# Second attention of a two-layer kernel: scores from unsplit fp32 q and k, two heads on the two halves of the array's rows

## The chip, the cores and the metric

The kernel runs on one core of a Trainium2 chip. The core has five engines that run side by side and meet at semaphores: TensorE (PE; its weight loads are listed apart as PEld), VectorE (DVE), ScalarE (ACT), GpSimd (POOL) and SyncE (SP), which here only starts DMAs. The metric is the device time of one execution in microseconds (us); smaller is better.

## The reference

An input x of 4 batches of 512 tokens, 256 wide, goes through two residual layers. The change touches the attention inside the second:

```python
# layer 1: x = x + layernorm(attention_1(layernorm(x)))   16 query heads, 4 key heads, 128 wide, rotary
# layer 2: x = x + layernorm(block_2(layernorm(x)))
def attention(h, wq, wk, wv, wo):            # inside block_2: NH=32 query heads, NKV=8 key heads, D=64
    q = (h @ wq).reshape(b, s, NH, D).transpose(0, 2, 1, 3)
    k = ...; v = ...                         # each key head serves 4 query heads
    scores = jnp.einsum('bhqd,bhkd->bhqk', q, k) / jnp.sqrt(jnp.float32(D))
    attn = jax.nn.softmax(jnp.where(causal, scores, min), axis=-1)
    return (attn @ v, heads side by side) @ wo
# block_2: h = x + attention(rmsnorm(x)); h + moe(rmsnorm(h))   8 experts, 2 per token
```

## The kernel before

The program is one block in which each engine has its own instruction list, written out by hand. Its stages, in microseconds of the profile: norms and loads (0 to 60), first attention (to about 720), norms (to 760), second attention (to 1590), router, experts in 23 blocks, final norm.

**Steps and slots.** Each attention runs 16 steps: 4 batches times 4 groups. In the second attention a group is 8 query heads (four 128-row tiles of q, two heads in each) and 2 key heads (one tile of k, one of v). A step has 32 slots, and slot u works on unit u: the scores of one head for one block of 128 queries against the 128, 256, 384 or 512 keys that the causal mask allows. For every slot all engines walk the same table (`Phase.slots`, `slot`), and its order is the order of every instruction list:

- PE: the scores of unit u (`scores`) with the mask added by a bf16 matmul, then the transposes of the probabilities of unit u-6 (`turn`, LAG = 6), then the slot's events: a projection of a tile of the next step ("project": slots 0, 2, 9, 17, 21, 26), the transposes of v (slot 5), the values of a tile of heads ("values": slots 7, 15, 23, 31), half of the output product (slots 11 and 14).
- DVE: reciprocal of the row sums of unit u-2, row maximum of unit u (`maximum`), normalisation of unit u-2 (`normalise`).
- ACT: copy of the transposed probabilities of unit u-6 (`take_turned`), exponentials of unit u (`exponentials`), then the slot's copies out of PSUM and the high parts of the weights (`w_hi`, `wo_hi`).
- POOL: the low parts of the weights (`w_lo`, L539; `wo_lo`, L546), and per projected tile the splits of `take_projected`.

Score banks: N_SCORE = 4, so PE may start unit u when the exponentials of unit u-4 are done. Turn banks: 2.

**fp32 by parts.** A product of full precision is made in two ways. A plain fp32 matmul is one instruction in the code and two passes (each with its own weight load) in the trace. Where fp32r is used, an operand is split into a rounded high part and the rest, and each matmul is one pass. The second attention's scores go the second way: for a head of 64 rows, `q_hl` holds the high part of q in one half of the 128 rows and the low part in the other, `k_hi` and `k_lo` hold the parts of k twice, once in each half, so two matmuls over all 128 rows (L668) give all four products. fp32r matmuls are kept at least 256 columns wide (`wide`). The splits are made by POOL: for a tile of q four instructions over 64 rows by 512 (L507, L512), for the tile of k eight (L522, L529). For the first key tile and the first query tile DVE does them (`split_first_keys`, `split_first_queries`), ahead of `scaled(acc, x, inv1, ...)`, which prepares the residual (L1057).

The first attention takes its scores as plain fp32 matmuls (L662) from `qT` and `kT`. The values of the second attention (L693) are plain fp32 matmuls of 128 rows by 64 columns: two heads side by side on the two halves of the array's columns. All tiles of the projections pass through one PSUM bank, `x_bank`.

Of the kernel before, what the change touches and what calls it, by code (L numbers as in the profile page):

```python
# [52 lines left out]
def program(nc, x_in, cos_in, sin_in, wa_in, ba_in, oa_in,  # L53
            wb_in, ob_in, ln_in, gate_in, w1_in, w2_in, w3_in, out):
    with ExitStack() as ctx:
# [19 lines left out]
        second_keys = ExitStack()  # L75
        k_hi = sb("k_hi", [P, 2, 2, S], F32R, stack=second_keys)
        k_lo = sb("k_lo", [P, 2, 2, S], F32R, stack=second_keys)
        second_keys.close()

# [40 lines left out]
        both, first_only, second_only = ExitStack(), ExitStack(), ExitStack()  # L120
# [23 lines left out]


        q_hl = sb("q_hl", [P, 2 * QTILES, S], F32R, stack=second_only)
        second_only.close()
# [91 lines left out]
        class Phase:  # L239
# [63 lines left out]

            def two_before(self, s, event):
# [16 lines left out]
        SPLIT_BY_VECTOR = 2  # L321
# [134 lines left out]
        def _(pool):  # L456
# [28 lines left out]
            def attention(ph):  # L485
                c = ph.sems

                def take_projected(sp_, t, parity, i, x_number, number):

                    pool.wait_ge(c["x_bank_empty"], x_number + 1)  # L490
                    if ph.first:
                        pool.tensor_tensor(times_cos[:, i, :], projected[:, i, :], cosT[:, :], ALU.mult)\  # L492
                            .then_inc(c["cos_ready"], 1)
                        return

                    high_seen = number + 1 - SPLIT_BY_VECTOR
                    if isinstance(sp_, int) and number == SPLIT_BY_VECTOR:
                        pool.wait_ge(c["q_ready"], 1)  # L500
                    if t < T_K:
                        if not (isinstance(sp_, int) and sp_ == 0):
                            pool.wait_ge(c["scores_ready"], (sp_ - 1) * ph.units + (t + 1) * ph.group)
                        halves = (slice(0, D2), slice(D2, P))
                        for n in range(2):
                            part = projected[halves[n], i, :]
                            ins = pool.tensor_tensor(q_hl[halves[n], 2 * t + n, :], part,  # L507
                                                     ones[halves[n], 0:1].broadcast_to([D2, S]), ALU.mult)
                        ins.then_inc(c["high_ready"], 1)
                        pool.wait_ge(c["high_ready"], high_seen)  # L510
                        for n in range(2):
                            ins = pool.tensor_tensor(q_hl[halves[1 - n], 2 * t + n, :], projected[halves[n], i, :],  # L512
                                                     q_hl[halves[n], 2 * t + n, :].bitcast(F32), ALU.subtract)
                        ins.then_inc(c["q_ready"], 1)
                        pool.wait_ge(c["q_ready"], QTILES * sp_ + t + 1)
                        return
                    buf = parity
                    for kv in range(2):
                        rows = slice(kv * D2, (kv + 1) * D2)
                        for half in range(2):  # L520
                            part = projected[rows, i, :]
                            ins = pool.tensor_tensor(k_hi[half * D2:(half + 1) * D2, buf, kv, :], part,  # L522
                                                     ones[rows, 0:1].broadcast_to([D2, S]), ALU.mult)
                    ins.then_inc(c["high_ready"], 1)
                    pool.wait_ge(c["high_ready"], high_seen)
                    for kv in range(2):
                        rows = slice(kv * D2, (kv + 1) * D2)
                        for half in range(2):
                            ins = pool.tensor_tensor(k_lo[half * D2:(half + 1) * D2, buf, kv, :],  # L529
                                                     projected[rows, i, :], k_hi[rows, buf, kv, :].bitcast(F32),  # L530
                                                     ALU.subtract)
                    ins.then_inc(c["k_ready"], 1)
                    pool.wait_ge(c["k_ready"], sp_ + 1)
# [18 lines left out]
                for n, t in enumerate(FIRST_TILES):  # L552
                    if ph.first or n >= SPLIT_BY_VECTOR:
                        take_projected(0, t, 0, n % 2, n, n)
# [3 lines left out]
                def slot(s, parity, u, of):  # L558
                    for e in ph.slots.get(u, []):
# [3 lines left out]
                        if kinds["rotate"](e):  # L563
# [51 lines left out]
        def _(pe):  # L615
# [11 lines left out]
            def attention(ph):  # L627
# [22 lines left out]

                def scores(s, parity, u):

                    h, q = u // QT, Q_ORDER[u % QT]
                    w = (q + 1) * P
                    dst = score_bank[u % N_SCORE]
# [771 lines left out]
```

## Time and profile before

| what | before |
|---|---|
| median of 3 runs | 2189.21 us (2185.21 to 2191.98) |
| the profiled execution: time / span | 2189.01 us / 2187.3 us |
| one step of the second attention | 50.3 us, 16 of them |
| busy in one such step: PE, DVE, ACT, POOL | 47.3, 39.7, 36.9, 35.8 us |

A profile row gives start and duration in us, the engine, the line of the code, the operation, out<-in with shape, and how many instructions it merges; a bracket at the end is idle time of the engine before it and what ended that. A matmul's duration runs from its issue to a modelled end; matmuls are pipelined, so the spacing of starts, not the duration, tells what one costs. A window row gives the window and its length, then for PE, PEld, DVE, ACT and POOL the busy time and the instructions, then the granted TensorE clock as a share of 2.4 GHz, the DMA share and GB/s.

### The profile page before, as it was taken

Reading aid. Unit: us, or ns where it says so; the run is one execution under the profiler, and the core shown is the slowest. Engines: PE = TensorE matmul, PEld = TensorE weight load, DVE = VectorE, ACT = ScalarE, POOL = GpSimd, SP = SyncE. Lnnn points to the kernel's source line nnn. Section 1 sums busy time; section 2 is a strip of 40 time slices with the busy share of each in tenths; the row PEclk is TensorE's granted clock in tenths of the full one; section 3 lists DMA queues with packets and bytes.
Section 4 is the critical chain, followed back from the end, with each engine's and each line's share of the span. In section 5 each row is a group of like instructions: output and inputs, shape, how many; then the busy total and the mean of one; then the engine's idle time right before and its main releaser. Section 6 shows DMA issues by size and latency. Waiting matters only on the chain.

```text
span 2187.3 us, 38201 instructions
## 1 busy us (share of the span) xinstructions
PE 1850.9 (85%) x12142; PEld 1477.1 (68%) x12142; DVE 1711.9 (78%) x3811; ACT 1249.6 (57%) x3537; POOL 1193.8 (55%) x1230
## 2 busy tenths in 40 slices
PE   4899999989989379999999999999841999999980
PEld 3676676667666356776777666766641999999980
DVE  6878878888885797787777778777651999898975
ACT  3655555655655257777777777777711555555540
POOL 4424434433431077677677667767107766666655
PEclk8999999999999689999999999999965999999995
DMA  5100100100110100000100000000005555555523
GB/s 197 39 25 25 49 25 25 49 25 25 39 34 10 39 15 25 25 25 26 48 26 25 25 25 25 25 25 25 11 13 208 178 202 201 197 179 185 183 79 112
DMA packets 83765, 148.95 MB, mean 68 GB/s; under 512 B 4640, under 2 KB 60448, under 8 KB 83232
## 3 DMA queue, kind: packets, MB, share of 16 engines
q1 hardware_dynamic: 80544, 138.71, 18.6%
q0 software_dynamic: 3072, 8.39, 1.2%
q8 instruction: 77, 1.26, 0.2%
q14 instruction: 72, 0.59, 0.1%
HBM read 128.74 MB, written 18.35 MB: 67 GB/s over the span
## 4 chain that ended last, share of the span: by engine, by line
PE 58%; DVE 21%; ACT 8%; issue 7%; POOL 4%; DMA 1%; SPq 0%; DVEq 0%; POOLq 0%; ACTq 0%
PE bank L678 7%; PE bank L693 7%; PE bank L688 5%; PE bank L668 5%; PE bank L662 4%; DVE gated_lo L1333 4%; DVE w_lo L1317 3%; PE bank L707 3%; PE bank L637 3%; PE bank L708 3%; PE bank L709 3%; PE bank L638 3%; PE bank L639 3%; PE bank L785 3%; DVE negmax L1113 3%
## 5 line engine op out<-in xcount | busy, mean ns | idle before, releaser
L906 ACT ACTIVATE probs<-bank,negmax 128x128 f32<-128x128 f32 (+3 forms) x768 | 412.3, 537 | 216.2 <-DVE negmax L1113 206.0
L1113 DVE TENSOR_REDUCE negmax<-bank 128x1 f32<-128x128 f32 (+3 forms) x768 | 364.3, 475 | 153.6 <-PE bank L670 152.9
L1125 DVE TENSOR_SCALAR probs<-probs,rinv 128x128 f32<-128x128 f32 (+3 forms) x768 | 482.0, 628 | 0.1
L917 ACT ACTIVATE probsT<-bank 128x128 f32<-128x128 f32 (+3 forms) x768 | 342.9, 447 | 241.6 <-PE bank L678 238.1
L678 PE MATMUL bank<-identity,probs 128*128 128x128 f32 x1920 | 342.8, 277 | 57.9 <-ACT probsT L917 38.3
L492 POOL TENSOR_TENSOR times_cos<-projected,cosT 128x512 f32<-128x512 f32 x80 | 112.7, 1409 | 335.0 <-ACT projected L889 335.0
L678 PEld LDWEIGHTS bank<-identity,probs 128*128 128x128 f32 x1920 | 207.2, 141 | 116.9 <-DVE probs L1125 65.5
L507 POOL TENSOR_TENSOR q_hl<-projected,ones 64x512 fp32r<-64x512 f32 x126 | 135.2, 1073 | 174.9 <-issue 130.2
L539 POOL TENSOR_TENSOR w_lo<-w_qkv,w_hi 128x256 fp32r<-128x256 f32 x200 | 170.9, 854 | 88.9 <-ACT w_hi L864 77.8
L785 PE MATMUL bank<-slot_hi,w_hi 128*128 128x256 f32 x736 | 210.7, 286 | 2.0 <-DVE slot_lo L1308 2.0
L786 PE MATMUL bank<-slot_lo,w_hi 128*128 128x256 f32 x736 | 209.0, 284 | 0.0
L787 PE MATMUL bank<-slot_hi,w_lo 128*128 128x256 f32 x736 | 208.9, 284 | 0.0
L668 PE MATMUL bank<-k_hi,q_hl 128*128 128x256 f32 (+2 forms) x512 | 200.3, 391 | 0.0
L637 PE MATMUL bank<-hT_hi,w_hi 128*128 128x512 f32 x384 | 173.4, 452 | 26.6 <-ACT projected L891 9.9
L707 PE MATMUL bank<-wo_hi,oT_hi 128*128 128x256 f32 x512 | 153.8, 300 | 39.6 <-ACT projected L889 34.7
L662 PE MATMUL bank<-kT,qT 128*128 128x128 f32 (+3 forms) x512 | 182.1, 438 | 0.0
L670 PE MATMUL bank<-causal_b,identity_b 128*128 128x128 bf16 x768 | 174.1, 227 | 0.0
L512 POOL TENSOR_TENSOR q_hl<-projected,q_hl 64x512 fp32r<-64x512 f32 x126 | 163.9, 1301 | 8.6
L668 PE MATMUL bank<-k_lo,q_hl 128*128 128x256 f32 (+2 forms) x512 | 165.0, 322 | 0.0
L906 ACT ACTIVATION_READ_ACCUMULATOR probs<-bank,negmax 128x1 f32 x768 | 162.3, 211 | 0.0
L994 ACT ACTIVATE rectified<-bank 128x256 f32<-128x256 f32 x184 | 70.3, 382 | 158.5 <-PE bank L787 156.9
L693 PE MATMUL bank<-probsT,v 128*64 128x512 f32 (+3 forms) x1024 | 152.0, 439 | 7.9 <-ACT v L898 6.6
(164 smaller groups left out, 5141.2 us busy)
## 6 DMA issues: line engine op xcount, KB each, us to landing
w_even<-w_in_dram SPq DMA_DIRECT2D x36, 1024.0 KB, 7.0
w_odd<-w_in_dram SPq DMA_DIRECT2D x33, 1024.0 KB, 7.1
w_qkv<-wa_in_dram SPq DMA_DIRECT2D x17, 768.0 KB, 4.4
w_qkv<-wb_in_dram SPq DMA_DIRECT2D x17, 768.0 KB, 4.4
w_o<-oa_in_dram SPq DMA_DIRECT2D x16, 512.0 KB, 3.7
w_o<-ob_in_dram SPq DMA_DIRECT2D x16, 512.0 KB, 4.1
slot_tok<-slot_rows SPq DMA_DIRECT2D x23, 256.0 KB, 9.5
slot_results<-result SPq DMA_DIRECT2D x23, 256.0 KB, 2.2
```

Source lines behind the costliest of these rows:

```text
L637: pe.matmul(x_bank[:, :], w_hi[:, k, cols], hT_hi[:, k, rows], start=(k == 0), stop=False)
L662: pe.matmul(dst[:, 0:w], qT[:, h, q * P:w], kT[:, parity, 0:w], start=True, stop=False)
L668: pe.matmul(dst[:, 0:wide], q_hl[:, h, q * P:w], part[:, parity, kv, 0:wide], start=(n == 0), stop=False)
L678: mm = pe.transpose(turn_bank[u % N_TURN][:, k * P:(k + 1) * P], probs[:, u % N_PROB, k * P:(k + 1) * P], identity[:, :])
L693: mm = pe.matmul(o_bank[i * D2:(i + 1) * D2, k * P:S], v[:, parity, k, kv * D2:(kv + 1) * D2], probsT[:, j % 2, i, k, k * P:S], start=(k = ...
L707: pe.matmul(half, oT_hi[:, j, rows], wo_hi[:, j, :], start=(j == 0), stop=False)
L785: pe.matmul(half, w13_hi[:, n, k, cols], slot_hi[:, par, k, :], start=(k == 0), stop=False)
L786: pe.matmul(half, w13_hi[:, n, k, cols], slot_lo[:, par, k, :], start=False, stop=False)
L906: act.activation(probs[:, i, 0:w], score_bank[u % N_SCORE][:, 0:w], ACT.Exp, bias=negmax[:, i:i + 1], accum_out=rowsum[:, i:i + 1])\
L917: act.activation(probsT[:, j % 2, i, 0:q + 1, q * P:(q + 1) * P], turn_bank[u % N_TURN][:, 0:(q + 1) * P].rearrange("p (k n) -> p k n", n= ...
L1113: dve.tensor_reduce(negmax[:, i:i + 1], score_bank[u % N_SCORE][:, 0:(Q_ORDER[u % QT] + 1) * P], AX_X, ALU.max, negate=True).then_inc(c["m ...
L1125: dve.tensor_scalar(probs[:, i, 0:w], probs[:, i, 0:w], rinv[:, i:i + 1], None, ALU.mult)\
```

## The change

The scores of the second attention are made from `qT` and `kT`, unsplit, by plain fp32 matmuls of 64 rows. The columns of wq (and the rows of wo) are put in another order on the host, so that a tile of q holds a head of the first key head in rows 0 to 63 and a head of the second in rows 64 to 127, which is where `kT` has these key heads. Two units, one for each half, are computed at every even slot; a head pair's units come as 128, 128, 256, 256, 512, 512, 384, 384 keys (before, a head's four units came as 128, 256, 512, 384).

- ACT copies the projections straight into `qT` and `kT`; PE waits for that copy (`x_bank_empty`) where it waited for the split.
- `take_projected` on POOL and the two first splits on DVE are gone in the second attention; `w_lo` and `wo_lo` stay.
- A pair waits for the exponentials of unit u-3 (both of its banks), where unit u waited for those of unit u-4.
- The matmuls of the values take the half of v that belongs to the half of the pair. Everything else has its place in the table as before.

```diff
+            def queries_of(self, u):
+
+                return (Q_ORDER[u % QT], 0) if self.first else (Q_ORDER[u % self.group // 2], u % 2)
...
-                    if u % ph.group == 0:
-                        pe.wait_ge(c["q_ready"], QTILES * s + u // ph.group + 1)
-                    if u == 0:
-                        pe.wait_ge(c["k_ready"], s + 1)
-                    pe.wait_ge(c["probs_ready"], s * ph.units + u + 1)
...
-                        kv, wide = h // 4, max(w, 2 * P)
-                        for n, part in enumerate((k_hi, k_lo)):
-                            pe.matmul(dst[:, 0:wide], q_hl[:, h, q * P:w], part[:, parity, kv, 0:wide],
-                                      start=(n == 0), stop=False)
...
+                    elif u % 2 == 0:
+                        pe.wait_ge(c["probs_ready"], s * ph.units + u + 2)
+                        for i in range(2):
+                            rows = slice(i * D2, (i + 1) * D2)
+                            pe.matmul(score_bank[(u + i) % N_SCORE][:, 0:w], qT[rows, h, q * P:w],
+                                      kT[rows, parity, 0:w], start=True, stop=False)
+                        for i in range(2):
+                            mask(u + i)
...
-                            kv = j // 2
...
-                                               v[:, parity, k, kv * D2:(kv + 1) * D2],
+                                               v[:, parity, k, i * D2:(i + 1) * D2],
...
+                    elif t == T_K:
+                        dst = kT[:, sp_ % 2, :]
                     else:
-                        dst = projected[:, i, :]
+                        dst = qT[:, t, :]
+                        before = ("scores_ready", (sp_ - 1) * ph.units + (t + 1) * ph.group) if sp_ else (None, 0)
...
-                    split_first_keys()
-                    split_first_queries()
                     scaled(acc, x, inv1, shifts=norm_shift)
```

On PE, in slots 30 and 31 of a step: `k_hi`, `q_hl` and `kT`, `qT` feed the scores, `causal_b` the mask, `identity,probs` are transposes. Before:

```order
L668 MATMUL bank2<-k_hi,q_hl 128x512
L668 MATMUL bank2<-k_lo,q_hl 128x512
L670 MATMUL bank2<-causal_b,identity_b 128x128
L678 MATMUL bank4<-identity,probs 128x128
L668 MATMUL bank3<-k_hi,q_hl 128x384
L668 MATMUL bank3<-k_lo,q_hl 128x384
L670 MATMUL bank3<-causal_b,identity_b 128x128
L678 MATMUL bank5<-identity,probs 128x128 x2
L693 MATMUL bank6<-probsT,v 64x512 x2
```

and after, from slot 30 to the first pair of the next step:

```order
L638 MATMUL bank2<-kT,qT 128x384
L638 MATMUL bank3<-kT,qT 128x384
L616 MATMUL bank2<-causal_b,identity_b 128x128
L616 MATMUL bank3<-causal_b,identity_b 128x128
L648 MATMUL bank4<-identity,probs 128x128
L648 MATMUL bank5<-identity,probs 128x128
L662 MATMUL bank6<-probsT,v 64x512 x2
L662 MATMUL bank6<-probsT,v 64x384 x2
L662 MATMUL bank6<-probsT,v 64x256 x2
L662 MATMUL bank6<-probsT,v 64x128 x2
L638 MATMUL bank0<-kT,qT 128x128
L638 MATMUL bank1<-kT,qT 128x128
```

Two matmuls, mask and transposes of one unit have become two matmuls (one for each half of the rows) for two units, both masks, and then the transposes of two units. On POOL, in one step of the second attention, before:

```order
L522 TENSOR_TENSOR k_hi<-projected,ones 64x512 x4
L529 TENSOR_TENSOR k_lo<-projected,k_hi 64x512 x4
L539 TENSOR_TENSOR w_lo<-w_qkv,w_hi 128x2x128
L507 TENSOR_TENSOR q_hl<-projected,ones 64x512 x2
L512 TENSOR_TENSOR q_hl<-projected,q_hl 64x512 x2
L539 TENSOR_TENSOR w_lo<-w_qkv,w_hi 128x2x128
```

and after, over two and a half steps:

```order
L502 TENSOR_TENSOR w_lo<-w_qkv,w_hi 128x2x128 x5
L509 TENSOR_TENSOR wo_lo<-w_o,wo_hi 128x256
L502 TENSOR_TENSOR w_lo<-w_qkv,w_hi 128x2x128
L509 TENSOR_TENSOR wo_lo<-w_o,wo_hi 128x256 x3
L502 TENSOR_TENSOR w_lo<-w_qkv,w_hi 128x2x128 x5
```

The splits of q and k between the weights' low parts are gone. On DVE, where the second attention starts (`hT_lo` ends the turning of the rows, `acc<-x` is the residual, `negmax` the first row maximum), before:

```order
L1173 SCALAR_TENSOR_TENSOR hT_lo<-bank7,ln_w,hT_hi 128x512
L1139 CAST k_hi<-projected 64x512 x4
L1143 TENSOR_TENSOR k_lo<-projected,k_hi 64x512 x4
L1152 CAST q_hl<-projected 64x512 x2
L1156 TENSOR_TENSOR q_hl<-projected,q_hl 64x512 x2
L1057 TENSOR_SCALAR acc<-x,inv1,norm_shift 128x256 x16
L1113 TENSOR_REDUCE negmax<-bank0 128x1
```

and after:

```order
L1119 SCALAR_TENSOR_TENSOR hT_lo<-bank6,ln_w,hT_hi 128x512
L1119 SCALAR_TENSOR_TENSOR hT_lo<-bank7,ln_w,hT_hi 128x512
L1030 TENSOR_SCALAR acc<-x,inv1,norm_shift 128x256 x16
L1086 TENSOR_REDUCE negmax<-bank0 128x1
L1086 TENSOR_REDUCE negmax<-bank1 128x1
```

The residual now follows `hT_lo` directly and waits for no projection.

## Rows read from the trace of the kernel before

**Rows 1.** The page, first part: busy time, share of the span, instructions.

```profile
PE 1850.9 (85%) x12142; PEld 1477.1 (68%) x12142; DVE 1711.9 (78%) x3811; ACT 1249.6 (57%) x3537; POOL 1193.8 (55%) x1230
```

**Rows 2.** Chain that ended last, second attention: the same values, one step apart.

```profile
1063.83 2.30 PE bank L693 x16
...
1114.16 2.31 PE bank L693 x16
```

**Rows 3.** Busy time in one step of the second attention (columns: see above).

```profile
1064.00:1114.30 50.30, 47.26 (x330) 35.20 (x328) 39.67 (x103) 36.91 (x115) 35.77 (x35) 1.00 0.09 27
```

**Rows 4.** Timeline, PE: transposes or values that waited, slots 21, 29, 30, 6, 7.

```profile
1110.94 0.52 PE L678 MATMUL bank<-identity,probs 128*128 128x128 f32 x3 [0.45 <-ACT probsT L917]
...
1123.00 0.52 PE L678 MATMUL bank<-identity,probs 128*128 128x128 f32 x3 [1.19 <-DVE probs L1125]
...
1124.35 0.30 PE L678 MATMUL bank<-identity,probs 128*128 128x128 f32 x1 [0.29 <-ACT probsT L917]
...
1136.50 0.30 PE L678 MATMUL bank<-identity,probs 128*128 128x128 f32 x1 [0.66 <-ACT probsT L917]
...
1138.08 1.08 PE L693 MATMUL bank<-probsT,v 128*64 128x512 f32 x4 [0.44 <-ACT v L898]
```

**Rows 5.** Timeline, PE: scores 512 keys wide, then 256 wide after transposes.

```profile
1107.97 0.40 PE L668 MATMUL bank<-k_hi,q_hl 128*128 128x512 f32 x1
...
1108.45 0.23 PE L670 MATMUL bank<-causal_b,identity_b 128*128 128x128 bf16 x1
...
1109.05 0.39 PE L678 MATMUL bank<-identity,probs 128*128 128x128 f32 x2
...
1109.51 0.23 PE L670 MATMUL bank<-causal_b,identity_b 128*128 128x128 bf16 x1
...
1109.58 0.61 PE L678 MATMUL bank<-identity,probs 128*128 128x128 f32 x4
```

**Rows 6.** Timeline, PE and weight loads: into, through and out of the values.

```profile
1102.58 0.27 PE L678 MATMUL bank<-identity,probs 128*128 128x128 f32 x1
1102.78 0.65 PE L693 MATMUL bank<-probsT,v 128*64 128x512 f32 x2
...
1103.26 0.14 PEld L693 LDWEIGHTS bank<-probsT,v 128*64 128x64 f32 x2 [0.29 <-issue]
...
1103.69 0.14 PEld L693 LDWEIGHTS bank<-probsT,v 128*64 128x64 f32 x2 [0.29 <-issue]
...
1104.87 0.28 PE L693 MATMUL bank<-probsT,v 128*64 128x128 f32 x2
...
1105.08 0.19 PEld L668 LDWEIGHTS bank<-k_hi,q_hl 128*128 128x128 f32 x1 [0.17 <-issue]
...
1105.43 0.23 PE L670 MATMUL bank<-causal_b,identity_b 128*128 128x128 bf16 x1
```

**Rows 7.** A POOL split of 12 steps, then DVE normalisations beside it and without.

```profile
L512 POOL TENSOR_TENSOR q_hl<-projected,q_hl 64x512 fp32r<-64x512 f32 x96 | 125.0, 1302 | 6.6
...
1117.09 2.71 POOL L512 TENSOR_TENSOR q_hl<-projected,q_hl 64x512 fp32r<-64x512 f32 x2
...
1117.21 1.45 DVE L1125 TENSOR_SCALAR probs<-probs,rinv 128x512 f32<-128x512 f32 x1
...
1122.45 0.47 DVE L1125 TENSOR_SCALAR probs<-probs,rinv 128x512 f32<-128x512 f32 x1
```

**Rows 8.** Timeline: the start of the second attention, DVE, PE and ACT.

```profile
747.91 5.26 DVE L1057 TENSOR_SCALAR htok<-x,scale,shift 128x256 f32<-128x256 f32 x16
...
769.20 14.28 DVE L1057 TENSOR_SCALAR acc<-x,inv,norm_shift 128x256 f32<-128x256 f32 x16
...
772.71 0.33 PE L670 MATMUL bank<-causal_b,identity_b 128*128 128x128 bf16 x1
...
774.35 1.28 ACT L906 ACT_TABLE_LOAD   x1
...
783.83 0.37 ACT L906 ACTIVATE probs<-bank,negmax 128x128 f32<-128x128 f32 x1 [8.20 <-DVE negmax L1113]
```

More of the change, by code:

```diff
@@ L302, in parity_of, with columns, x_after @@
                 return self.number_of(s if isinstance(s, int) else 2 - parity, event, "rotate") % 2
+            def queries_of(self, u):
+                return (Q_ORDER[u % QT], 0) if self.first else (Q_ORDER[u % self.group // 2], u % 2)
+            def columns(self, u):
+                return (self.queries_of(u)[0] + 1) * P
+            def x_after(self, s, t):
+                if s == 0 and t in FIRST_TILES:
+                    return FIRST_TILES.index(t) + 1
+                e = next(e for ev in self.slots.values() for e in ev if e[:2] == ("project", t))
+                return self.number_of(s - e[2], e, "x") + 1
             def two_before(self, s, event):
@@ L490, in take_projected @@
                     pool.wait_ge(c["x_bank_empty"], x_number + 1)
[L491 to L532, printed above, removed]
@@ L562, in slot @@
                             continue
-                        if kinds["rotate"](e):
+                        if ph.first and kinds["rotate"](e):
                             take_projected(s + d, arg, (parity + d) % 2, ph.parity_of(s, parity, e),
@@ L649, in turn_v, with mask @@
                     mm.then_inc(c["v_psum_ready"], 1)
+                def mask(u):
+                    q, w = ph.queries_of(u)[0], ph.columns(u)
+                    pe.matmul(score_bank[u % N_SCORE][:, q * P:w], identity_b[:, :], causal_b[:, :],
+                              start=False, stop=True).then_inc(c["scores_ready"], 1)
                 def scores(s, parity, u):
-                    h, q = u // QT, Q_ORDER[u % QT]
-                    w = (q + 1) * P
-                    dst = score_bank[u % N_SCORE]
+                    q, w, h = ph.queries_of(u)[0], ph.columns(u), u // ph.group
+                    if u == 0:
+                        pe.wait_ge(c["k_ready"], s + 1) if ph.first else pe.wait_ge(c["x_bank_empty"], ph.x_after(s, T_K))
@@ L661, in scores @@
                     if ph.first:
[L662 to L671 removed]
+                        pe.wait_ge(c["probs_ready"], s * ph.units + u + 1)
@@ new lines, in scores @@
+                        pe.matmul(score_bank[u % N_SCORE][:, 0:w], qT[:, h, q * P:w], kT[:, parity, 0:w],
+                                  start=True, stop=False)
+                        mask(u)
+                    elif u % 2 == 0:
[6 more added lines that the diff above has]
+                            mask(u + i)
@@ L901, in exponentials @@
                 def exponentials(s, u):
-                    w = (Q_ORDER[u % QT] + 1) * P
+                    w = ph.columns(u)
                     i = u % N_PROB
@@ L929, in attention @@
                 for n, t in enumerate(FIRST_TILES):
-                    before = ("k_ready", 1) if n == 2 else ("q_ready", max(n - 2, 0))
+                    before = (None, 0) if not ph.first else ("k_ready", 1) if n == 2 else ("q_ready", max(n - 2, 0))
                     take_projection(0, t, n % 2, n, before)
```

64 lines of the change are left out of this document (19 added, 45 removed).

## The prediction, made before the changed kernel had run

> **What bounds the kernel now.** I read the page first, and there the busy shares: PE leads with 85%, POOL has 55% [rows 1]. These are averages over stages, and the change lies in the second attention alone, so I went to the chain that ended last. In that stage it repeats itself, and the same values of two neighbouring steps stand 50.33 us apart [rows 2]. Sixteen such steps are 805 us, and what the change is worth is decided inside one of them, times 16. The window of one step shows PE busy 47.3 of 50.3 us at the full granted clock (1.00, the level of 2.4 GHz), DVE 39.7, ACT 36.9, POOL 35.8 [rows 3]. So PE is the bound, with two reservations that the timeline shows. PE waits at five places of each step, in slots 6, 7, 21, 29 and 30, for normalised probabilities (DVE) or for copies by ACT; the brackets add up to 3.0 us [rows 4]. And the longest wait, 1.19 us for DVE in slot 29, has POOL behind it: a normalisation 512 wide takes 1.45 us while POOL makes the split of a q tile, and 0.47 us when it doesn't [rows 7]. POOL's splits are not on the path themselves, but they slow the engine that is.
>
> **The first look says faster, and why I don't stop there.** The change removes two matmuls over 128 rows per unit and puts in one plain fp32 matmul of 64 rows, two of them side by side. What is to be weighed is three things: PE's time for the scores, PE's waits, and the start of the stage.
>
> **PE's scores before.** I cost a unit by starts, from the point at which the next instruction would have begun to the start of its mask. Transposes follow each other at 0.11 us (four take 0.61, the last one's length is 0.27 to 0.28) [rows 5, 6]. A unit 256 wide behind transposes: the second of those at 1109.05 starts at 1109.16, its slot ends at 1109.27, the mask starts at 1109.51, so 0.24 us; units of 128 keys cost the same, as they are computed 256 wide. A unit of 512 keys: 1107.97 to 1108.45, 0.48 [rows 5]. For 384 I take the middle, 0.36. A head is 0.24 + 0.24 + 0.36 + 0.48 = 1.32, two heads 2.64 us.
>
> **PE's scores after.** No row shows matmuls of 64 rows. The nearest are the values: plain fp32, two heads on halves of the columns, two passes each. There the two halves run together: two records start at 1102.78, the second passes at 1103.26, and the next key block follows at 1103.69, so a pass 512 wide takes 0.43 us for both halves [rows 6]. If halves of rows behave like halves of columns, a head pair streams 1280 columns twice: 2560 x 0.43/512 = 2.15 us. That alone would be 0.5 us less than 2.64. But the same rows show what the way in and out costs. The transpose at 1102.58 is over at 1102.69, the first weight load starts at 1102.78: 0.09 us. The first pass takes 0.48 instead of 0.43, since its weights, 64 columns, can't be loaded ahead: 0.05, so I take 0.11 for the 128 columns of a score. On the way out the last pass starts at 1104.87 and is 0.11 long, yet the next load starts at 1105.08: 0.10 us [rows 6]. The mask's weights then lie bare as well, an estimate of 0.05. Together 0.35 us for each excursion, and the change makes 16 of them in a step. A head pair costs 2.15 + 4 x 0.35 = 3.55. One excursion of four follows the values, where the way out (0.10) is paid today already, and today's unit there costs 0.45 (1104.98 to 1105.43) instead of 0.24 [rows 6]. So the difference is 3.55 - 0.10 - 2.64 - 0.21 = **+0.60 us per head pair**: PE gets slower, not faster.
>
> What rows 6 show at the way in and out bears on a rule of the Trainium skill, TensorEngine Tiling (Array Packing), Key Properties: changing the tiling mode, not just the tile, drains the engine. The trace agrees for columns (0.09 and 0.10 us); that no such gap stands at other changes of instruction, as between mask and transposes, fits it too. By the rule the price is due here; without it the head pair would be the 2.15 us above.
>
> **PE's waits.** A bracket counts only from the modelled end of the mask, 0.23 us after its start, while transposes normally start 0.07 behind it (1109.51 to 1109.58) [rows 5]; each wait of transposes therefore costs 0.16 more than its bracket. Slots 21, 29 and 30: 0.45 + 1.19 + 0.29 + 3 x 0.16 = 2.4 us per step [rows 4]. They arise because PE outruns the others where few events lie: slots 24 to 31 are for PE 2.64 of scores, 8 masks x 0.07, 20 transposes x 0.11, a projection (six passes of 0.24, 1.4) and values (2.3), 9.1 us, against a quarter of DVE's 39.7, 9.9 [rows 3]. After the change PE needs 3.55 there instead of 2.64, so 10.0, ACT a quarter of 36.9, 9.2, and DVE less than 9.9, as the splits that stretch its normalisations are gone (L512 alone stands 96 times in 12 steps, at 1.3 us [rows 7]). PE no longer outruns anyone. The new, tighter rule for banks (unit u-3 instead of u-4) then has slack. I leave 0.3 us of 2.4. In slots 0 to 7 it is ACT that PE waits for (0.66 and 0.44, with 0.16 to 1.3 us [rows 4]); ACT's work there stays, among it four copies of projections and weights and that of v, so the +0.60 of this head pair disappears in the wait and nothing is won.
>
> A step: 3 head pairs x 0.60 = +1.8, waits -2.1, first head pair 0: **-0.3 us, -5 us in 16 steps**. What next bounds it is PE alone.
>
> **The start of the stage.** DVE does the first splits, and only then the residual, which POOL's splits stretch to 14.28 us; an operation of the same shape takes 5.26 without them [rows 8]. The first exponential starts at 783.83, though the first mask stands at 772.71. After the change the residual waits for nothing and is done long before the scores. What is late then is ACT's table load, over at 774.35 + 1.28 = 775.6: **-8 us**.
>
> Costed at nothing: ACT's copies write elsewhere, same count and shape; PE's waits for x_bank_empty are older than those for the splits; ACT's new wait, for the scores that last read the tile of q it overwrites, is met already, since PE's own list has those scores ahead of the projection (tile 0 in slot 17 needs unit 7, tile 3 in slot 0 unit 31 of the step before); the values read another half of v; DMAs, SP and the other stages are untouched, and POOL keeps its own order of weight splits with no wait added.
>
> **Sum**, against the profiled execution's 2189.0 us (the median of the runs is 2189.2): 2189.0 - 5 - 8 = **2176 us**; with 0.3 us more or less per step in waits and bare loads 2166 to 2190. About 0.3% (6.6 us) is what a measurement of this kernel tells from no change.
>
> **Rivals.**
> 1. *Halves of rows cost no way in and out.* Then a head pair is 2.15 against 2.85, -0.7, three of them -2.1; PE is again faster than ACT in slots 24 to 31 (8.6 to 9.2), so I leave 1.0 of the waits. -3.5 per step, -56 - 8: 2125. For it speaks only that no row shows rows halved; against it, rows 6.
> 2. *The weights of the halves load one after the other.* In the values they load together, but with 64 columns each. Four loads of 0.11 per pair put 0.11 on each pair and as much again on the narrowest, 0.55 per head pair, 1.65 per step for three: +26, 2202.
> 3. *The waits stay*, since banks now come free by twos and ACT sets the pace of the stretches with few events: +2.1 x 16 = 34, 2210. Against it: 10.0 to 9.2 above.
> 4. *The halves don't overlap fully*; the kernel gets slower. If the second matmul's first pass starts only with the first one's second, a pair takes three pass times instead of two: +1.07 per head pair, three of them 3.2, and the first one exceeds its cover of 1.3 by 0.4: +3.6 x 16 = 58, 2234. If nothing overlaps (the change doesn't do what it says), four pass times: +2.15 x 3 + 1.45 = 7.9, 2302. It decides early: beyond 0.27 us per head pair (13 us over 48), an eighth of the 2.15, the gain is gone. Against it stand the two records of each pass at one start [rows 6].
>
> For the three pass times a rule can be cited, the Trainium skill, TensorE: Matmul & The Clock Gate, What overlaps and what doesn't: matmuls start and end strictly in program order. With both passes of one matmul ahead of those of the other this would give rival 4's 2234; the same page's figure of 3.07 times for four row tiles speaks for overlap of whole matmuls. The trace has the passes of two halves alternating, as far as columns go.
>
> **How the numbers follow.** Forecast 0.40; rival 1 0.23; rival 2 0.09; rival 3 0.10; rival 4 0.07 and 0.09; the rest 0.02. The range 2120 to 2215 holds the first four, 0.82. Faster: rival 1 and about two thirds of the forecast, 0.50; within 0.3%: 0.14; slower: rivals 2 to 4, 0.36.
>
> **What would show it.** Step period: 50.0 (forecast), about 47 (rival 1), 51.6 to 53.9 (2 to 4). Starts of the scores: both halves' first passes together, 0.43 apart from the second at 512; a gap of about 0.2 us from the last transpose's start to the first load and 0.10 behind the last pass. POOL busy below 10 us a step and normalisations 512 wide near 0.5. No wait above 0.3 in slots 21, 29 and 30, the ones in 6 and 7 kept, shorter. First exponential near 776. The forecast is wrong first of all if rows aren't like columns.

## The result, and the profile after

The kernel after took 2170.09 us (median of 4 runs, 2168.22 to 2171.29), the kernel before, on the same chip, 2190.6 (2185.21 to 2193.38): a ratio of 0.9909, 95% interval 0.9887 to 0.9930. It is faster by 0.9%; the forecast was 2176. The profiled executions stand 18.9 us apart (spans of 2187.25 and 2168.32). This is where they lie, by the starts of instructions in the two traces:

| point | before | after | difference |
|---|---|---|---|
| last part of the normalised input of the second attention (hT_lo) | 757.70 | 754.26 | -3.4 |
| first values | 800.40 | 786.63 | -13.8 |
| values 2 steps later | 901.44 | 886.55 | -14.9 |
| values 12 steps after those | 1505.47 | 1486.15 | -19.3 |
| last values | 1583.26 | 1562.27 | -21.0 |
| end | 2187.25 | 2168.32 | -18.9 |

The first 3.4 us aren't put down to the change: no edit touches the work up to there, and in the profiled executions of this document that point lies anywhere from 751.5 us (e6) to 759.8 (e4). What brings the 3.4 is not settled; a granted clock of 0.55 from 35 to 45 us, where the execution after had 1.00, is not enough, as e3 has the same 0.55 and its point at 754.4. What is left is a start of the second attention that is 10.3 us shorter, steps that give 7.2 us more by the last values, and 2.1 us given back in the stages behind, which no edit touches either: they take 604.0 us before, 606.1 after, and 602.1 to 606.1 in the executions of all variants.

First the page, part 1, then the chain (same values, one step apart; it answers to [rows 2]) and the window of that kind of step ([rows 3]):

```profile
PE 1865.8 (86%) x12142; PEld 1410.7 (65%) x12142; DVE 1560.9 (72%) x3799; ACT 1249.2 (58%) x3537; POOL 755.8 (35%) x858
```

```profile
1320.78 2.38 PE bank L662 x16
...
1370.74 2.38 PE bank L662 x16
```

```profile
1070.98:1120.94 49.96, 48.58 (x329) 31.37 (x329) 30.72 (x103) 36.89 (x116) 7.48 (x11) 1.00 0.09 28
```

A step takes 49.96 us where it took 50.33. PE is busy 1.3 us longer in it (48.58), DVE 9.0 us less, POOL 28 us less, ACT the same. PE works more and waits less; that is the whole change in a step. The waits of one step, in the timeline (columns as in [rows 4]):

```profile
1070.98 2.37 PE L662 MATMUL bank<-probsT,v 128*64 128x512 f32 x16 [0.76 <-ACT v L872]
...
1107.69 0.30 PE L648 MATMUL bank<-identity,probs 128*128 128x128 f32 x1 [0.21 <-ACT probsT L890]
...
1119.87 0.30 PE L648 MATMUL bank<-identity,probs 128*128 128x128 f32 x1 [0.41 <-ACT probsT L890]
```

Slots 21 and 29, with the longest wait of before (1.19), have none; slot 30 keeps 0.21 and slot 6 has 0.41 where it had 0.66. In slot 7 the wait for v has grown from 0.44 to 0.76.

Scores as pairs in the timeline, 256 keys wide and then 512 (the first L638 row holds the two first passes of both halves, from a window that ends ahead of the second ones; x4 is the whole pair):

```profile
1101.15 0.49 PE L638 MATMUL bank<-kT,qT 64*128 64x256 f32 x2
1101.26 0.19 PEld L638 LDWEIGHTS bank<-kT,qT 64*128 64x128 f32 x2
```

```profile
1101.15 0.30 PEld L638 LDWEIGHTS bank<-kT,qT 64*128 64x128 f32 x4 [0.17 <-issue]
1101.15 0.70 PE L638 MATMUL bank<-kT,qT 64*128 64x256 f32 x4
...
1101.79 0.28 PE L616 MATMUL bank<-causal_b,identity_b 128*128 128x128 bf16 x2
...
1103.76 0.60 PE L648 MATMUL bank<-identity,probs 128*128 128x128 f32 x4
1104.29 0.30 PEld L638 LDWEIGHTS bank<-kT,qT 64*128 64x128 f32 x4 [0.17 <-issue]
1104.29 1.13 PE L638 MATMUL bank<-kT,qT 64*128 64x512 f32 x4
...
1105.35 0.28 PE L616 MATMUL bank<-causal_b,identity_b 128*128 128x128 bf16 x2
```

Both halves start their first pass together, and the weights of the second passes load 0.11 us later, under the first ones. From the first load to the mask a pair 512 wide takes 1.06 us, one 256 wide 0.64. Two passes of 0.43 are 0.86 [rows 6], so 0.20 us is bare at either width: 0.11 for the first weights and 0.10 for the way out. The way in: the four transposes at 1103.76 start 0.11 apart, the last slot ends at 1104.20, the load comes at 1104.29, 0.09 later.

The start of the stage (DVE, then ACT; it answers to [rows 8]):

```profile
754.92 5.25 DVE L1030 TENSOR_SCALAR acc<-x,inv,norm_shift 128x256 f32<-128x256 f32 x16
```

```profile
770.02 1.28 ACT L880 ACT_TABLE_LOAD   x1
771.32 0.37 ACT L880 ACTIVATE probs<-bank,negmax 128x128 f32<-128x128 f32 x1
```

The residual is done at 760.2, long ahead of the first scores; the first exponential starts behind the table load at 771.32, where it started at 783.83, 12.5 us earlier, or 9.1 without the 3.4.

### The profile page after: what moved, and what is told of

It reads as the page before. It is cut to its first block, busy times and chain, and to the rows that moved or that the text cites. A ratio compares the mean times of both kernels' runs of the same rounds, so it can differ in the third digit from the quotient of the medians.

```text
span 2168.3 us, 37721 instructions
## 1 busy us (share of the span) xinstructions
PE 1865.8 (86%) x12142; PEld 1410.7 (65%) x12142; DVE 1560.9 (72%) x3799; ACT 1249.2 (58%) x3537; POOL 755.8 (35%) x858
## 4 chain that ended last, share of the span: by engine, by line
PE 66%; DVE 16%; ACT 6%; issue 6%; POOL 4%; DMA 1%; SPq 0%; DVEq 0%; POOLq 0%; ACTq 0%
PE bank L648 9%; PE bank L638 7%; PE bank L662 7%; PE bank L658 5%; PE bank L631 4%; DVE gated_lo L1277 4%; PE bank L600 4%; PE bank L602 3%; PE bank L601 3%; DVE w_lo L1261 3%; PE bank L676 3%; PE bank L677 3%; PE bank L678 3%; PE bank L754 3%; PE bank L616 3%
## 5 line engine op out<-in xcount | busy, mean ns | idle before, releaser
L648 PE MATMUL bank<-identity,probs 128*128 128x128 f32 x1920 | 316.8, 275 | 25.0 <-ACT probsT L890 24.7
L1098 DVE TENSOR_SCALAR probs<-probs,rinv 128x128 f32<-128x128 f32 (+3 forms) x768 | 337.0, 439 | 0.1
L648 PEld LDWEIGHTS bank<-identity,probs 128*128 128x128 f32 x1920 | 210.9, 141 | 88.5 <-issue 42.7
L638 PE MATMUL bank<-kT,qT 64*128 64x128 f32 (+3 forms) x1024 | 207.6, 482 | 1.0 <-ACT probs L880 1.0
L602 PE MATMUL bank<-hT_hi,w_lo 128*128 128x512 f32 x384 | 154.8, 403 | 0.0
L509 POOL TENSOR_TENSOR wo_lo<-w_o,wo_hi 128x256 fp32r<-128x256 f32 x128 | 107.2, 838 | 135.0 <-ACT wo_hi L839 128.6
L601 PE MATMUL bank<-hT_lo,w_hi 128*128 128x512 f32 x384 | 154.2, 402 | 0.0
L658 PE MATMUL bank<-probsT,v 128*128 128x512 f32 (+3 forms) x512 | 149.3, 434 | 1.9 <-DVE oT_lo L1103 1.6
```

Source lines behind the costliest of these rows:

```text
L602: mm = pe.matmul(x_bank[:, :], w_lo[:, k, cols], hT_hi[:, k, rows], start=False, stop=(k == KT - 1))
L638: pe.matmul(score_bank[(u + i) % N_SCORE][:, 0:w], qT[rows, h, q * P:w], kT[rows, parity, 0:w], start=True, stop=False)
L648: mm = pe.transpose(turn_bank[u % N_TURN][:, k * P:(k + 1) * P], probs[:, u % N_PROB, k * P:(k + 1) * P], identity[:, :])
L658: mm = pe.matmul(o_bank[:, k * P:S], v[:, parity, k, :], probsT[:, j % 2, 0, k, k * P:S], start=(k == 0), stop=(k == QT - 1))
L1098: dve.tensor_scalar(probs[:, i, 0:w], probs[:, i, 0:w], rinv[:, i:i + 1], None, ALU.mult)\
```

## The experiments

**Is it GpSimd's work that made TensorE wait?** The kernel before, its splits left out after two steps (PE's and ACT's waits for them end at step 2 likewise):

```diff
+                    if sp_ >= 2:
+                        return
                     high_seen = number + 1 - SPLIT_BY_VECTOR
```

> The kernel before, with GpSimd's splits of q and k left out from step 2 of the second attention on (the scores of 14 of its 16 steps use the high and low parts of steps 0 and 1). TensorE's instructions are those of the kernel before. Theory (GpSimd's splits stretch VectorE's normalisations, and TensorE's waits in slots 21, 29 and 30 come from that): the 512-wide normalisation stays near 0.5 us, the step falls from 50.33 to about 48.2 us, 14 x 2.1 = 30 us less, 2190 -> 2160 (2155 to 2168). Rival (the waits in the kernel after went because scores come in pairs and TensorE is busier, not because GpSimd is idle): the step stays at 50.3, 2186 to 2194.

Measured: 2174.72 (2169.15 to 2179.36), ratio 0.9944 [0.9922, 0.9965] to the kernel before. Two values one step apart in the chain, and who PE waited for in 599.6 us, which are 12.2 steps (us in total, times, longest):

```profile
1177.44 2.38 PE bank L697 x16
...
1226.74 2.38 PE bank L697 x16
```

```profile
PE bank L682 <- ACT probsT L921: 15.2, 36, 0.7
PE bank L697 <- ACT v L902: 5.3, 12, 0.4
PE bank L682 <- DVE probs L1129: 3.7, 12, 0.3
```

The step is 49.30 us, 1.03 less, between the two expectations. As long a stretch of before has 14.3 us of waits for DVE and 16.8 for ACT's transposed probabilities; here DVE's are down to 3.7, and ACT's, 15.2, are nearly all still there. So GpSimd lay behind most of the waits for DVE and hardly behind those for ACT.

**And what does GpSimd's rest do for the new kernel?** The kernel after, with the old splits made of a constant into buffers that nobody reads:

```diff
+                        for n in range(count):
+                            ins = pool.tensor_tensor(idle_hi[halves[n % 2], n // 2, :], cosT[halves[n % 2], :],
+                                                     ones[halves[n % 2], 0:1].broadcast_to([D2, S]), ALU.mult)
...
+                        for n in range(count):
+                            ins = pool.tensor_tensor(idle_lo[halves[1 - n % 2], n // 2, :], cosT[halves[n % 2], :],
+                                                     idle_hi[halves[n % 2], n // 2, :], ALU.subtract)
```

> The kernel after, with GpSimd cutting a constant into two scratch buffers that nobody reads, with the count, the shapes and the places of the splits of the kernel before; no other engine waits for them. e1 has set the size: without GpSimd's splits the old kernel's step was 49.30 in place of 50.33. Theory (GpSimd's work costs this kernel what it cost the old one): GpSimd is busy some 35 us per step, TensorE waits for DVE's probabilities again, step 49.96 -> about 51.0, and the start loses several us as well, since the low halves of the weights queue behind the splits as in e3: 2186 to 2200, middle 2192. Rival (a slower TensorE, not GpSimd's rest, took the waits away): normalisations stretch, the step stays at 49.96 and only the start is later: 2170 to 2180.

Measured: 2179.90 (2174.72 to 2188.43, 10 runs), ratio to before 0.9965 [0.9950, 0.9980]. The normalisations 512 wide over 12 steps, here and then in the kernel after, and PE's waits in 599.6 us, here (11.9 steps) and then in the kernel after (12.0):

```profile
L1117 DVE TENSOR_SCALAR probs<-probs,rinv 128x512 f32<-128x512 f32 x97 | 82.7, 853 | 0.0
```

```profile
L1098 DVE TENSOR_SCALAR probs<-probs,rinv 128x512 f32<-128x512 f32 x97 | 50.4, 519 | 0.0
```

```profile
PE bank L667 <- ACT probsT L909: 11.1, 25, 0.5
PE bank L681 <- ACT v L891: 9.2, 12, 0.8
```

```profile
PE bank L662 <- ACT v L872: 9.9, 13, 0.8
PE bank L648 <- ACT probsT L890: 7.5, 24, 0.4
```

The normalisations are stretched as they were (0.85 against 0.52 us), yet PE never waits for DVE, and the step is 50.33 us (884.51 to 934.81 to 985.16 in the chain), 0.37 more than without the splits. As to the waits for DVE the rival is right: with the new scores PE doesn't wait for the stretched work. Some 0.3 of the 0.37 us stand in PE's waits for ACT's transposed probabilities, 11.1 us here against 7.5; why ACT's copies come later beside the splits, no run shows. The step is read from one execution, which took 5.8 us more than the median of its ten runs. With e1 this makes a table of the step:

| | GpSimd splits | GpSimd rests |
|---|---|---|
| old scores | 50.33 (before) | 49.30 (e1) |
| new scores | 50.33 (e5) | 49.96 (after) |

Read by rows, GpSimd's rest is worth 1.03 us to the old kernel and 0.37 to the new one. Read by columns, the new scores change nothing while GpSimd splits and cost 0.67 us once it rests.

**What of the start?** The kernel before, with the residual ahead of the first splits:

```diff
+                    scaled(acc, x, inv1, shifts=norm_shift)
                     split_first_keys()
                     split_first_queries()
-                    scaled(acc, x, inv1, shifts=norm_shift)
```

> The kernel before, with VectorE's sixteen residual scalings of the start of the second attention put ahead of its splits of the first keys and the first queries; nothing else. Theory (part of the kernel after's earlier start is that the scalings no longer lie between the first splits and the first maximum, beside GpSimd): the first maxima come up to 8 us earlier, the step stays at 50.33: 2182 to 2186. Rival (the start is gained because the splits of the first keys and queries themselves are gone from VectorE's way): they now come after the scalings and delay the first scores as much as the scalings delayed the first maxima, within 3 us of the kernel before, 2187 to 2193.

Measured: 2186.95 (12 runs), ratio 0.9998 [0.9987, 1.0009]. No difference, though the first exponential comes 11.5 us earlier (8.2 when the input's 3.3 is taken off). The timelines of ACT, POOL and PE:

```profile
772.30 0.37 ACT L906 ACTIVATE probs<-bank,negmax 128x128 f32<-128x128 f32 x1
...
791.34 0.42 ACT L864 ACTIVATE w_hi<-w_qkv 128x256 fp32r<-128x256 f32 x1 [4.90 <-DMA w_qkv<-wb_in_dram]
```

```profile
780.48 2.22 POOL L507 TENSOR_TENSOR q_hl<-projected,ones 64x512 fp32r<-64x512 f32 x2
782.77 2.60 POOL L512 TENSOR_TENSOR q_hl<-projected,q_hl 64x512 fp32r<-64x512 f32 x2
785.45 1.53 POOL L539 TENSOR_TENSOR w_lo<-w_qkv,w_hi 128x256 fp32r<-128x256 f32 x2
```

```profile
792.18 0.87 PE L678 MATMUL bank<-identity,probs 128*128 128x128 f32 x3 [5.47 <-ACT probsT L917]
```

Behind the residual stands a second queue. POOL makes a low half of the weights (785.45) only after the splits of q; until the last low half is made the buffer of the weights isn't free, the next weights come by DMA until 791.3, and ACT, which has the copy of those weights ahead of a copy of transposed probabilities in its list, stands 4.90 us, PE 5.47. The first values come only 1.7 us earlier, counted from the input. In e5, which has the early residual and the busy POOL, the same place shows:

```profile
794.89 0.42 ACT L852 ACTIVATE w_hi<-w_qkv 128x256 fp32r<-128x256 f32 x1 [6.21 <-DMA w_qkv<-wb_in_dram]
```

From the input to the first values it is 42.7 us before (and in e1, which starts alike), 41.0 in e3, 40.4 in e5 and 32.4 after. Of the 10.3 us, 2.3 are there in e5, with the early residual and the new scores but GpSimd kept busy; the other 8 come with GpSimd's empty queue. Both expectations of e3 missed why: the rival's total is right, but the first maximum wasn't late.

**What do the halves cost and save?** First all matmuls of scores over 128 rows (no halves, so nothing overlaps and the tiling doesn't change):

```diff
-                            rows = slice(i * D2, (i + 1) * D2)
+                            rows = slice(0, P)
```

> The kernel after, but each score matmul runs over all 128 rows instead of one half (it adds up both heads' products, so it leaves out the separation of the two heads). As many matmuls, of the same widths, no change of the array's tiling, and nothing overlaps. Theory (a way into and out of the halves costs 0.35 us per pair of units, 1.4 per head pair, and the overlap of the halves saves half of the passes' time, 2.15 us per head pair): a head pair's scores take 4.3 + 0.2 in place of 3.45 us, TensorE 1.05 us more per head pair, 4 per step, of which some 0.5 to 1 is hidden in slots 0 to 7: step 53 to 54, total 2218 to 2236. Rival (the halves don't overlap much, or the way in and out costs more than thought): no slower than the kernel after, 2165 to 2180.

Then the halves one at a time, each followed by its own mask:

```diff
                         for i in range(2):
                             rows = slice(i * D2, (i + 1) * D2)
...
                                       kT[rows, parity, 0:w], start=True, stop=False)
-                        for i in range(2):
                             mask(u + i)
```

> The kernel after, with each half's score matmul followed at once by its own mask, so the halves never lie side by side and the array's tiling changes 32 times each way in a step, not 16. Against e4 (as many passes, none side by side, no change of tiling; step 53.19) this adds 32 ways in and out. Theory (0.35 us each): +11.2 us per step, step 64.4, total about 2400 (2370 to 2415). Rival (the way in and out costs little, half of it or less): step below 58.8, below 2312.

Measured: e4 2221.85 (2219.80 to 2226.32), ratio 1.0161 [1.0142, 1.0181], as the theory said; e7 2345.53 (2 runs), ratio 1.0716 [1.0696, 1.0735], between its two. Windows of one step, e4 and e7:

```profile
882.45:935.65 53.20, 52.64 (x329) 37.66 (x329) 30.91 (x103) 37.22 (x116) 7.42 (x11) 1.00 0.08 26
```

```profile
851.01:912.31 61.30, 61.30 (x329) 36.49 (x329) 32.44 (x103) 37.16 (x114) 7.33 (x10) 1.00 0.07 22
```

(61.30 - 52.64) / 32 = 0.27 us for a way into and out of the halves, where 0.35 was forecast and 0.30 can be read off the timeline of after (0.09 + 0.11 + 0.10). The timeline of e7 has the clearest line of the study, one half alone, 256 wide:

```profile
1101.50 0.70 PE L638 MATMUL bank<-kT,qT 64*128 64x256 f32 x2
1102.13 0.23 PE L616 MATMUL bank<-causal_b,identity_b 128*128 128x128 bf16 x1
```

0.63 us for one half; in the kernel after the pair of both halves takes 0.64. The second half is free, and the overlap is complete. The rule that the prediction cited, that changing the tiling mode drains the engine (the Trainium skill, TensorEngine Tiling (Array Packing), Key Properties), agrees with the 0.27 us.

**What does PE wait for now?** The kernel after with v copied out of its bank by DVE (the first part of the diff is ACT's list, the second DVE's):

```diff
-                        elif kind == "turn_v":
+                        elif kind == "turn_v" and ph.first:
                             take_v(s + d, (parity + d) % 2)
...
+                    dve.tensor_copy(v[:, parity, :, :], o_bank[:, :].rearrange("p (i d) -> p i d", i=QT))\
+                        .then_inc(c["o_bank_empty"], 1)
...
+                        if e[0] == "turn_v" and e[2] in of and not ph.first:
+                            take_v(s + e[2], (parity + e[2]) % 2)
```

> The kernel after, with the copy of v out of its bank in the second attention done by VectorE instead of ScalarE (one 128x512 copy per step, 0.64 us). Theory (in slots 0 to 7 TensorE waits for ScalarE's queue, in which the copy of v stands: 0.8 us per step for v itself, and part of the 0.6 us per step for transposed probabilities): step 49.96 -> 49.2, total 2158 (2152 to 2164). Rival (VectorE comes to the copy no earlier than ScalarE did, or the next wait takes its place): within 4 us of 2170.

Measured: **2156.59** (2154.15 to 2165.40), ratio to before 0.9866 [0.9845, 0.9887], where the kernel after has 0.9909 [0.9887, 0.9930]. All that PE still waited for in 12.2 steps, and the window of a step:

```profile
PE bank L648 <- ACT probsT L890: 7.5, 24, 0.4
```

```profile
1079.35:1128.49 49.14, 48.51 (x329) 31.39 (x328) 31.03 (x103) 36.57 (x113) 7.50 (x10) 1.00 0.09 28
```

The wait of 0.76 us per step for v is gone, the step is 0.82 shorter, and the first values come 4.1 us earlier after the input. This is the fastest version here; PE is busy 99% of its step.

**Could the old scores be kept with the splits elsewhere?** By e1 they would allow 49.30 us. The high parts by ACT and the low parts by DVE, both straight from the bank of the projection, POOL none (a q tile; k has four copies and four subtractions):

```diff
+                            for n in range(2):
+                                ins = act.activation(q_hl[halves[n], 2 * t + n, :], x_bank[halves[n], :], ACT.Copy,
+                                                     scale=D2 ** -0.5)
...
+                    dve.wait_ge(c["high_ready"], number + 1)
...
+                        for n in range(2):
+                            ins = dve.scalar_tensor_tensor(out=q_hl[halves[1 - n], 2 * t + n, :],
+                                                           in0=x_bank[halves[n], :], scalar=D2 ** -0.5,
+                                                           in1=q_hl[halves[n], 2 * t + n, :].bitcast(F32),
+                                                           op0=ALU.mult, op1=ALU.subtract)
...
+                    ins.then_inc(c["x_bank_empty"], 1)
```

> The kernel before with its scores (two passes over high and low parts, no halves), but the splits made elsewhere: ScalarE writes the high parts straight from the projection's bank (two copies of 64 rows for a q tile, four for k), VectorE the low parts from the same bank, GpSimd none. ScalarE gets some 7 copies of 0.6 us more per step (36.9 -> 41), VectorE 12 operations of 0.65 us (30.9 -> 39); TensorE's work is the old one, 47.3 us. Theory (what the change gained is GpSimd's rest, the full-precision scores cost 0.66 us per step against e1's 49.30): if the added copies hide, step 49.3 and the start as in the kernel after, 2160. Rival (ScalarE is what TensorE waits for in slots 0 to 7, and the projection's bank comes free later): each step pays 1 to 2 us, step 50.3 to 51.3, 2175 to 2192.

Measured: 2438.33, ratio 1.1142 [1.1117, 1.1167], step 67.1 us: both expectations missed it by far. DVE in the second attention, one group, and a step in which DVE stands:

```profile
L1124 DVE SCALAR_TENSOR_TENSOR q_hl<-bank,q_hl 64x512 fp32r<-64x512 f32 x96 | 66.1, 689 | 101.9 <-ACT q_hl L857 101.2
```

```profile
1085.31 1.39 DVE L1124 SCALAR_TENSOR_TENSOR q_hl<-bank,q_hl 64x512 fp32r<-64x512 f32 x2 [2.64 <-ACT q_hl L857]
```

I had counted busy time (DVE 39 of 50 us) and not that DVE now waits in its own list, with the next maxima behind it, for ACT, whose copy stands behind an exponential. So once more, with DVE three slots later (and the events of v, k, q and the outputs one slot later):

```diff
-                    for e in ph.slots.get(u, []):
+                    for e in ph.slots.get(u - LOW_LAG, []):
                         if not ph.first and kinds["rotate"](e) and e[2] in of:
                             split_low(s + e[2], e[1], ph.number_of(s, e, "rotate"))
```

> e6 once more (old scores in two passes, high parts by ScalarE, low parts by VectorE, GpSimd idle), but VectorE takes the low parts three slots after the projection instead of in the same slot, and v, k, q and the outputs move by one slot so that their bank is free in time. In e6 VectorE stood still for ScalarE's copies 144 us in the second attention, in front of the next maxima, and a step took 67 us. Theory (it was the place in VectorE's order that cost the time, not the work): VectorE no longer waits for a high part, step 49.3 to 51, total 2160 to 2190. Rival (the projection's bank, held until VectorE has read it, is what PE now waits for, as its outputs did in e6 for k's low part, 4.2 us a time): step above 53, total above 2220.

Measured: 2424.40, ratio 1.1067 [1.1047, 1.1088], step 66.1. The rival is right; PE's waits in 600 us, 9.1 steps:

```profile
PE bank L649 <- ACT probsT L903: 40.3, 81, 1.4
PE bank L605 <- DVE q_hl L1125: 40.1, 27, 1.6
PE bank L678 <- DVE k_lo L1132: 26.0, 9, 2.9
PE bank L664 <- ACT v L884: 7.9, 9, 0.9
```

DVE no longer stands for a high part, but the projection's bank, the only one, is held until DVE has read it, and the next projections and outputs wait 66 us for it. That no other placement would work isn't shown by these two.

**Could fewer ways in and out be had?** e8 with two pairs in a row:

```diff
-                    elif u % 2 == 0:
-                        pe.wait_ge(c["probs_ready"], s * ph.units + u + 2)
+                    elif u % 4 == 0:
+                        pe.wait_ge(c["probs_ready"], s * ph.units + u + 4)
```

> e8 (v copied by VectorE, step 49.15) with two score pairs in a row, so the array's tiling changes 8 times each way in a step instead of 16: four matmuls of 64 rows, then four masks. All four score banks must be free before them, not two. Theory (a way in and out costs 0.27 us, as e7 against e4 shows, and TensorE is 99% busy in e8): -2.2 us per step if the banks come free in time, step 47.0, total 2122. Rival (with all four banks filled at once there is no bank left in which the next scores could be made while ScalarE works on the last ones; TensorE then waits for probabilities in each of the eight groups, 0.5 to 1.5 us a time): +2 to +10 us per step, 2190 to 2310.

Measured: 2271.68, ratio 1.0364 [1.0347, 1.0382], step 55.63, the rival's range. PE's waits in 600 us, 10.8 steps:

```profile
PE bank L639 <- ACT probs L881: 53.6, 40, 2.1
PE bank L649 <- ACT probsT L891: 27.1, 54, 0.8
```

The merging saves what it should where it stands: two pairs, 512 and 384 wide, take 1.70 us to the mask (1099.27 to 1100.97), singly 1.06 + 0.85 and a second way in of 0.09. But the scores now wait 5.0 us per step for their banks.

## Why the prediction was right, and where it wasn't

1. **PE's scores: +0.60 us per head pair, three pairs, +1.8 per step.** The kind of each cost was right: full overlap, a way in of 0.09, bare weights of 0.11, a way out of 0.10. The estimate of 0.05 for the mask's weights was too much: first weights, passes and way out (0.11 + 0.86 + 0.10) already fill the 1.06 us up to the mask. A head pair is 2.15 + 4 x 0.30 = 3.35, not 3.55; by the prediction's own subtraction (2.64 + 0.10 + 0.21) it is 0.40 dearer, not 0.60. But the first head pair wasn't free, as the step on slots 0 to 7 had it: PE's wait for v grew by 0.32 us, and even in e4, whose step is 3.2 us longer, 0.6 of it is left. Why ACT's copy of v comes later isn't shown. Four pairs at 0.40 are +1.6. Two mis-sizings that nearly cancel, which is luck.
2. **The waits: -2.1.** In slots 21, 29 and 30 0.21 us is left, with the 0.16 behind a bracket 0.37, against 0.3 forecast: -2.0. In slots 6 and 7, forecast to stay but get shorter, one is 0.25 shorter, the other 0.32 longer: +0.1. So 1.6 - 2.0 + 0.1 = -0.3, and the step moved by -0.37, where -0.3 stood.
3. **Why the waits went.** The prediction gave two reasons, PE slower and DVE relieved of POOL, and didn't weigh them. e5 does: with POOL as busy as before, the new scores end every wait for DVE. They are slower and come in pairs, and no run parts the two; in e4, in pairs and slower still, the waits for ACT's transposed probabilities are gone as well. e1 does the other half: POOL's rest alone takes away most of DVE's waits and hardly any of ACT's. What the prediction read in rows 7 (the longest wait has POOL behind it) was true of the kernel before, but it isn't the way by which POOL's rest pays in the kernel after: there it is worth 0.37 us a step, 6 us of the whole, mostly in waits for ACT. Without it the step would be what it was.
4. **The start: -8 us.** It gave 10.3. The step that failed is "What is late then is ACT's table load": with the residual moved and POOL still busy, what is late next is the chain of splits, low halves of weights, their DMA, ACT's copy and PE, and 8 of the 10 us would not have come (e3, e5). They came since the same edit empties POOL's queue. The prediction had costed that queue ("POOL keeps its own order of weight splits") at nothing in both directions; it was the larger term, and the size came out near by luck.
5. **What was costed at nothing.** ACT's new wait and the bank rule show no wait of their own in a step. The 2.1 us that the stages behind gave back lie within what these stages differ by from execution to execution.
6. **The rivals.** Rival 1 (no way in and out) falls to e7's 0.27 us and the 0.20 bare in each pair. Rival 2 (weights in turn) falls: the four loads of a pair begin within 0.11 us. Rival 3 (waits stay) falls to the step. Rival 4 falls to one half alone taking as long as two. For its three pass times the prediction cited a rule, that matmuls start and end strictly in program order (the Trainium skill, TensorE: Matmul & The Clock Gate, What overlaps and what doesn't); here the first passes of both matmuls run side by side, and a pair takes two pass times.

So the largest part of the gain, 8 of some 17 us, is GpSimd's queue at the start of the stage; some 2 us come at that start even with GpSimd busy, and some 7 are the steps.

## What to carry to other kernels

When a change both slows one engine and relieves another, don't add up the parts as if they were independent: make the table of four (each part alone, both, neither), as the wait that the one removes may be gone through the other already. Before a gain at the start of a stage is put down to one late operation, look for the next queue behind it (here POOL's splits, a buffer, its DMA, another engine's list) and ask whether the edit empties that one too. And before work is moved to an engine with time to spare, write down behind what it will stand in that engine's list and which bank it holds meanwhile: busy times left DVE some 11 us of a step to spare in e6, which lost 17 a step.

## What the runs showed of the hardware that was not expected

A half of 64 rows alone takes as long as both together (0.63 and 0.64 us, 256 wide), so the second of two heads is free, and the whole price of the pair is 0.27 to 0.30 us of entering, bare weights and leaving.

TensorE's clock made e6 worse than its waits alone: PE is busy 53.9 us in a step of it, where it is 47.3 before, with about as many matmuls (339 and 330). Over 400 us of the second attention the granted clock is 1.00 before and after (2.4 GHz throughout) and 0.91 in e6 and e9. In four-microsecond windows of e6 it falls behind stretches in which PE stood; PE is the first number after the length, the granted clock the third from the end:

```profile
1077.00:1081.00 4.00, 1.73 (x15) 1.37 (x13) 3.37 (x10) 1.90 (x6) 0.00 (x0) 1.00 0.00 0
1081.00:1085.00 4.00, 3.60 (x14) 2.62 (x14) 1.31 (x5) 3.40 (x11) 0.96 (x1) 0.67 0.02 4
```

PE was busy 1.73 of 4.00 us, and in the next four microseconds a mean of 0.67 was granted, so part of them at the lower level, 1.2 GHz; PE then does less with the same work in front of it. In the kernel before the start shows the same: 0.61 from 784.9 to 788.9, right behind 8.5 us without a matmul, and after the change 1.00 from 776 to 784.
